# The shared expert's quarters in another order, three weight buffers and three rounded experts in a layer of RWKV attention and mixture of experts

### What is the reference?

```python
x = x + attn(_layernorm(x))          # k, v, r = mixes of x and its predecessor @ W; scan over time; @ W_output
flat = _layernorm(x)                 # per core: 2048 tokens x 1024
probs = softmax(flat @ router_w + router_bias)
top_w, top_i = top_k(probs, 2)       # normalised: combine (tokens x 16)
routed = combine[:, 15:16] * flat
for e in range(15):
    y = silu(flat @ expert_gate_w[e]) * (flat @ expert_up_w[e]) @ expert_down_w[e]   # 1024 -> 512 -> 1024
    routed = routed + combine[:, e:e + 1] * y
gate = causal_conv(flat, conv_w)     # 3 taps, 1024 -> 512
shared = silu(gate) * (flat @ shared_up_w) @ shared_down_w
x = x + shared + routed
```

### What does the change do?

The shared expert begins with quarters 2 and 3, whose turned rows stay on chip: quarter 2 in ln2T, quarter 3 in lnT, which the attention no longer needs by then. l2T_d and its stores and loads are gone. For quarters 0 and 1, which now run between experts 0 to 7, rows are loaded from ln2_d into two small buffers (l2r), turned by TensorE ("ts") and copied to ln2T and lnT by ScalarE and VectorE. The shared down products of quarters 0 and 1 run in pairs within experts 4, 5, 8 and 9. In the attention's last quarter, output products and layernorm of the quarter before come up to two units earlier.

Three weight buffers (0, 1, 2) take turns from the start of the expert stage, with a fourth when the shared weights are done with; all of expert 0 is asked for at attention unit 24, expert 1 and the first piece of expert 2 at the end of the attention. Only experts 4, 7 and 10 are rounded ahead, all 9 pieces during the attention. Refills of a buffer's pieces 1 and 2 are issued one expert later than before, after the wait on the buffer's user. To make room, xgT and hE have one buffer in place of two, the output tiles (ysb) five in place of six, and the last four x1 tiles lie in other places, loaded later.

```diff
-BUF = [0, 1, 0, 1, 0, 1, 0, 1, 0, 1, 2, 0, 3, 1, 2]
-CASTED = (3, 5, 7, 9, 11, 13)
-CAST_UNITS = [n for n in range(6, 24) if n % 3 != 2]
-NY = 6
+BUF = [0, 1, 2, 0, 1, 2, 0, 1, 2, 3, 0, 1, 2, 3, 0]
+CASTED = (4, 7, 10)
+CAST_UNITS = range(7, 24, 2)
+NY = 5
+WO_LAST = {1: [(0, 0), (0, 1)], 2: [(1, 0)], 3: [(1, 1)], 4: [(2, 0), (2, 1)], 5: [(3, 0)], 6: [(3, 1)]}
+LN2_AT = {4: 0, 5: 1, 6: 2}
+LN2_LAST = {3: 0, 5: 1, 6: 2, 7: 3}
...
-           ("g", s(1, 0)), ("rk", 3), ("u", s(1, 0)), ("sd", 0),
-           ("g", s(1, 1)), ("sd", 1), ("u", s(1, 1)), ("sd", 2), ("idx", 0),
-           ("g", s(1, 2)), ("sd", 3), ("u", s(1, 2)), ("g", s(1, 3)), ("u", s(1, 3)), ("T", 0)]
...
+           ("g", s(3, 0)), ("rk", 3), ("u", s(3, 0)), ("sd", 8),
+           ("g", s(3, 1)), ("sd", 9), ("u", s(3, 1)), ("sd", 10), ("idx", 0),
+           ("g", s(3, 2)), ("sd", 11), ("ts", 0), ("u", s(3, 2)), ("ts", 1),
+           ("g", s(3, 3)), ("ts", 2), ("u", s(3, 3)), ("ts", 3), ("T", 0)]
     for e in range(NE):
         for ic in range(ICC):
             out += [("g", (("E", e), ic)), ("u", (("E", e), ic))]
             if e == 0:
-                out.append(("sd", 4 + ic))
-            if e == 8:
-                out += [("sd", 8 + 2 * ic), ("sd", 9 + 2 * ic)]
+                out.append(("sd", 12 + ic))
+            if e in (1, 2) and ic in (1, 3):
+                out.append(("ts", 4 + 2 * (e - 1) + ic // 2))
+            if e in (4, 5, 8, 9) and ic == 1:
+                n = 2 * (e - 4) if e < 8 else 2 * (e - 6)
+                out += [("sd", n), ("sd", n + 1)]
         if e < 8:
-            out += [("g", s(2 + e // 4, e % 4)), ("u", s(2 + e // 4, e % 4))]
+            out += [("g", s(e // 4, e % 4)), ("u", s(e // 4, e % 4))]
...
+            def turn_shared(g):
+                m = l2r_no[("ts", g)]
+                t.wait_ge(s_l2r[m % 2], 16 * (m // 2 + 1))
+                b = turn_bank("ts", g)
+                for kc in range(CC):
+                    mm = t.transpose(pt[b][:, kc, :], l2r[m % 2][:, 128 * kc:128 * (kc + 1)], EYE)
+                PE(mm, f"ts{g}")
...
             def land2(g):
...
                 if i == 0 and c >= 1:
-                    s_.wait_ge(s_l2T[c - 1], 16 * 4)
-                    s_.wait_ge(s_pe, MS(f"t:lg{c - 1}"))
...
                 if n == 24:
-                    expert_w(0, 0)
+                    for p in range(3):
+                        expert_w(0, p)
...
-                elif what == "u" and a[0][0] == "S" and m < len(pieces):
-                    g_.wait_ge(s_pe, MS(f"t:u{gn[a]}"))
-                    to_bf16(m)
-                    m += 1
                 if what == "dn":
-                    for e, p in w_next("u", (("E", a), 1)) + w_next("u", (("E", a), 3)) + w_next("dn", a):
+                    for e, p in w_next("u", (("E", a), 1)):
                         expert_w(e, p)
+                elif what == "u" and a[0][0] == "E" and a[0][1] >= 1 and a[1] % 2 == 1:
+                    e = a[0][1] - 1
+                    for e, p in w_next("u", (("E", e), 3)) if a[1] == 1 else w_next("dn", e):
+                        expert_w(e, p)
```

More of the change, by code:

```diff
@@ L138, in build_one @@
     EV = [place(f"EV{i}", [128, 2, 512], F32)[0] for i in range(2)]
-    x1r2, o_sg = place("x1r2", [128, C], F32)
+    x1r2, o_x2 = place("x1r2", [128, C], F32)
     x1r = [x1r0, x1r1, x1r2]
@@ L172, in build_one @@
     assert pos[0] <= 212863, pos[0]
-    w_off = [o_m0, o_m1, o_a, o_a + 24576]
-    wt = [place(f"wt{j}", [128, 3 * 4096], BF16, w_off[j])[0] for j in range(NW)]
+    wt0, _ = place("wt0", [128, 3 * 4096], BF16, o_m0)
+    w_off = [[o_m0, o_m0 + 8192, o_m0 + 16384], [o_m1, o_m1 + 8192, o_m1 + 16384],
+             [o_a + 40960, o_b, o_b + 8192], [o_a, o_a + 8192, o_a + 16384]]
+    wt = [[place(f"wt{j}_{p}", [128, 4096], BF16, w_off[j][p])[0] for p in range(3)] for j in range(NW)]
     cwS = [place(f"cwS{ic}", [128, 24, 128], BF16, o_a + 6144 * ic)[0] for ic in range(ICC)]
@@ L177, in build_one @@
     suS, _ = place("suS", [128, ICC, CC, 128], BF16, o_a + 24576)
[L178 to L181, removed]
+    sdS, _ = place("sdS", [128, ICC, C], BF16, o_a + 32768)
     hS = [place(f"hS{j}", [128, ICC, 512], BF16, o_y0 + 4096 * j)[0] for j in range(2)]
-    hE = [place(f"hE{j}", [128, ICC, CAP], BF16, o_y1 + 2560 * j)[0] for j in range(2)]
@@ L184, in build_one @@
[L184 to L190, removed]
+    hE, _ = place("hE", [128, ICC, CAP], BF16, o_y1)
@@ new lines, in build_one @@
+    tabS, _ = place("tabS", [128, NCOL, 2], F32, o_y1 + 2560)
+    idxS, _ = place("idxS", [128, NCOL], I32, o_y1 + 3072)
+    l2r = [place(f"l2r{j}", [128, C], BF16, o_y1 + 4096 + 2048 * j)[0] for j in range(2)]
+    xg = [place("xg0", [128, NTT, C], BF16, o_x + 4096)[0], place("xg1", [128, NTT, C], BF16, o_x1)[0]]
+    xgT, _ = place("xgT", [128, CC, CAP], BF16, o_x1 + 6144)
+    ysb = [place(f"ysb{j}", [128, C], F32, o)[0] for j, o in enumerate((o_t, o_t + 4096, o_t + 8192, o_x, o_x2))]
+    sg = [place(f"sg{j}", [128, 512], F32, o_t + 12288 + 2048 * j)[0] for j in range(2)]
@@ L213, in lns, with l2dst @@
     def lns(q):
-        return ln2T if q == S_LAST else lnS[q % 2]
+        return ln2T if q % 2 == 0 else lnT
+    def l2dst(g):
+        return lnT if g >= 12 else ln2T
     def xsrc(g):
@@ L232, in build_one @@
             gn[a] = len(gn)
+        if what == "T":
+            for j in range(NTT):
+                turn_no[("T", a * NTT + j)] = len(turn_no)
+        if what == "ts":
+            turn_no[("ts", a)] = len(turn_no)
+        if what in ("ts", "sd"):
+            l2r_no[(what, a)] = len(l2r_no)
+    turns = list(turn_no)
+    l2rs = list(l2r_no)
     with ExitStack() as st:
@@ L275, in w_free @@
             if f is None:
[L276 to L279, removed]
+                if BUF[e] == 3:
+                    eng.wait_ge(s_pe, MS(f"t:u{gn[(('S', 1), ICC - 1)]}"))
+                elif BUF[e] == 2 and p > 0:
+                    eng.wait_ge(s_pe, MS("t:wo15_1"))
+                else:
                     eng.wait_ge(s_pe, MS("t:r23" if BUF[e] == 0 else "t:r31"))
[L281 to L284, removed]
             elif p < 2:
@@ L290, in w_next @@
         def w_next(what, a):
-            if what == "u" and a == (("S", S_LAST), ICC - 1):
-                return [(BUF.index(2), p) for p in range(3)]
-            if what == "sd" and a == NT - 1:
+            if what == "u" and a == (("S", 1), ICC - 1):
                 return [(BUF.index(3), p) for p in range(3)]
@@ L302, in w_next, with turned @@
             return [(f, p) for f in range(e + 1, NE) if BUF[f] == BUF[e]][0:1]
+        def turned(eng, what, a):
+            if turn_no[(what, a)] % 2 == 0:
+                eng.wait_ge(s_sc, MS(f"s:x{what}{a}"))
+            else:
+                eng.wait_ge(s_dv, MS(f"v:x{what}{a}"))
         def acc_no(what, a):
@@ L432, in gate @@
                 if kind == "S":
-                    if q == 0:
+                    if q == 2:
                         t.wait_ge(s_cw[ic], 16)
-                    if ic == 0 and q < S_LAST:
-                        t.wait_ge(s_ls[q % 2], 16 * (q // 2 + 1))
+                    if ic == 0 and q >= 2:
+                        t.wait_ge(s_sc, MS(f"s:l2t{4 * q + 3}"))
+                    elif ic == 0:
+                        t.wait_ge(s_sc, MS(f"s:halo{4 * q}"))
+                        for g in range(4 * q, 4 * q + 4):
+                            turned(t, "ts", g)
                     for kk in range(3):
@@ L442, in gate @@
                     if ic == 0:
-                        last = ytile(q, NTT - 1)
-                        t.wait_ge(s_sc, MS(f"s:xt{last - last % 2}"))
-                        t.wait_ge(s_dv, MS(f"v:xt{last - 1 + last % 2}"))
+                        for j in range(NTT):
+                            turned(t, "T", ytile(q, j))
                     if ic % 2 == 0:
@@ L448, in gate @@
                     for kc in range(CC):
-                        mm = t.matmul(ps[:, pg, 0:CAP], w_gu(q, ic, 0)[:, kc, :], xgT[q % 2][:, kc, :],
+                        mm = t.matmul(ps[:, pg, 0:CAP], w_gu(q, ic, 0)[:, kc, :], xgT[:, kc, :],
                                       start=(kc == 0), stop=(kc == CC - 1))
@@ L468, in up @@
                     else:
-                        mm = t.matmul(ps[:, pu, 0:CAP], w_gu(q, ic, 1)[:, kc, :], xgT[q % 2][:, kc, :],
+                        mm = t.matmul(ps[:, pu, 0:CAP], w_gu(q, ic, 1)[:, kc, :], xgT[:, kc, :],
                                       start=(kc == 0), stop=(kc == CC - 1))
@@ L495, in shared_down, with turn_bank @@
                 PE(mm, f"sd{g}")
+            def turn_bank(what, a):
+                k = turn_no[(what, a)]
+                if k == 0:
+                    t.wait_ge(s_dv, MS(f"v:rkf{S_LAST}"))
+                elif k == 1:
+                    t.wait_ge(s_sc, MS("s:l2t15"))
+                else:
+                    turned(t, *turns[k - 2])
+                return k % 2
             def turn_rows(e):
```

(91 more changed lines are left out.)

121 lines of the change are left out of this document (54 added, 67 removed).

### Where does the old version spend its time?

The page is one execution under the profiler, slowest core; times in us unless marked ns, Lnnn a source line. Parts: engine busy times, 40 slices in busy tenths (PEclk is TensorE's granted clock), DMA queues, the critical chain, the costliest instruction groups (busy, mean ns, idle before and its releaser), DMA issues.

```text
span 948.7 us, 12064 instructions; the slowest of 8 cores (934.0 to 948.7 us)
## 1 busy us (share of the span) xinstructions
PE 675.8 (71%) x3784; PEld 336.8 (35%) x3784; DVE 403.7 (43%) x701; ACT 322.1 (34%) x580; POOL 207.6 (22%) x258
## 2 busy tenths in 40 slices
PE   1586687679689844658567798989798237759880
PEld 1232243334234411224224354545454113426440
DVE  4889879959988803302111221212223012212220
ACT  4372476586545702635001121212222001212320
POOL 1000000000042320110413232323333022316131
PEclk9998799989889976879797899999999778969995
DMA  7778899996938999927989899998989989999963
GB/s 174 154 163 152 112 156 181 159 183 129 176 101 147 212 204 170 192 35 145 146 165 153 185 193 217 186 233 167 227 168 215 203 178 214 208 196 167 183 112 57
DMA packets 51651, 159.29 MB, mean 168 GB/s; under 512 B 18576, under 2 KB 21776, under 8 KB 43136
## 3 DMA queue, kind: packets, MB, share of 16 engines
q0 software_dynamic: 20896, 98.87, 64.2%
q1 hardware_dynamic: 28384, 55.40, 21.1%
q10 hardware_dynamic: 2304, 4.20, 1.3%
HBM read 174.92 MB, written 63.40 MB: 251 GB/s over the span
## 4 chain that ended last, share of the span: by engine, by line
DMA 36%; PE 24%; DVE 16%; issue 9%; ACT 6%; SPq 5%; POOL 2%; DVEq 0%; ACTq 0%; POOLq 0%
DMA wt<-ew 9%; DMA xg<-ln_d,idxS 7%; DMA l2r<-ln_d 6%; DMA out<-ysb,idxS 6%; PE ps L439 5%; PE ps L521 4%; PE ps L365 4%; PE ps L449 3%; DMA out<-x1r 3%; DVE mix L601 3%; DMA x1r<-x 3%; DVE mix L597 2%; DVE EV L632 2%; PE ps L469 2%; SPq L1151 2%
## 5 line engine op out<-in xcount | busy, mean ns | idle before, releaser
L365 PE MATMUL ps<-mix,wqkv 128*128 128x512 bf16 x768 | 185.9, 400 | 37.8 <-DVE mix L601 24.9
L916 ACT ACTIVATE sg<-ps 128x320 f32<-128x320 f32 (+1 forms) x76 | 35.8, 471 | 267.6 <-PE ps L449 167.0
L365 PEld LDWEIGHTS ps<-mix,wqkv 128*128 128x128 bf16 x768 | 76.2, 102 | 136.8 <-issue 60.7
L521 PE MATMUL ps<-wt,hE 128*128 128x512 bf16 (+1 forms) x360 | 91.9, 389 | 3.5 <-DVE hE L723 0.8
L397 PE MATMUL ps<-wo_sb,yT 128*128 128x512 bf16 x256 | 65.3, 405 | 35.3 <-DVE yT L608 17.8
L1061 POOL DMA_INDIRECT out<-ysb,idxS x45 | 69.4, 1542 | 92.2 <-ACT ysb L931 32.6
L449 PE MATMUL ps<-xgT,wt 128*128 128x320 bf16 x480 | 76.9, 304 | 11.8 <-DMA wt<-ew 10.6
L493 PE MATMUL ps<-sdS,hS 128*128 128x512 bf16 x128 | 39.9, 468 | 58.2 <-DVE ysb L730 58.2
L439 PE MATMUL ps<-lnS,cwS 128*128 128x512 bf16 x288 | 72.9, 415 | 6.6 <-DMA lnS<-l2T_d 6.6
L469 PE MATMUL ps<-xgT,wt 128*128 128x320 bf16 x480 | 75.3, 300 | 0.0
L723 DVE TENSOR_TENSOR hE<-sg,ps 128x320 bf16<-128x320 f32 x60 | 29.2, 487 | 105.7 <-PE ps L469 105.7
(11 more groups left out here) (134 smaller groups left out, 871.3 us busy)
## 6 DMA issues: line engine op xcount, KB each, us to landing
wt<-ew POOLq DMA_DIRECT2D x27, 1024.0 KB, 29.5
wb_d<-ew POOLq DMA_DIRECT2D x18, 1024.0 KB, 15.4
wt<-wb_d SPq DMA_DIRECT2D x18, 1024.0 KB, 20.7
out<-ysb POOLq DMA_DIRECT2D x16, 512.0 KB, 13.4
xr<-x SPq DMA_DIRECT2D x14, 512.0 KB, 8.3
x1r<-x SPq DMA_DIRECT2D x14, 512.0 KB, 12.6
wqkv<-wqkv POOLq DMA_DIRECT2D x8, 768.0 KB, 8.7
out<-x1r SPq DMA_DIRECT2D x12, 512.0 KB, 11.3
```

The lines of the kernel that those rows point to most:

```text
L365: mm = t.matmul(ps[:, bank, :], wqkv[:, d, b, kc, :], mix[s % 2][:, b, kc, :], start=(kc == 0), stop=(kc == CC - 1))
L521: mm = t.matmul(ps[0:w, 4 + h, :], hE[e % 2][:, kc, o:o + w], w_dn(e)[:, kc, 512 * h:512 * (h + 1)], start=(kc == 0), stop=(kc == ICC - 1))
L916: SC(s_.activation(sg[n % 2][:, 0:w], ps[:, 2 * (n % 2), 0:w], AF.Silu), f"si{n}")
```

### What were the times without the change?

| | |
|---|---|
| time, median of 3 runs | 954.99 us (953.51 to 971.27) |
| the profiled execution's own time | 950.63 us |
| its span on the slowest core (core 6) | 948.7 us |
| spans of the 8 cores | 934.0 to 948.7 us |
| TensorE busy | 675.8 us, 71% |
| VectorE, ScalarE, GpSimd busy | 403.7, 322.1, 207.6 us |
| moved by DMA | 159.29 MB, 168 GB/s |

### What was expected?

From 360 us on, transfers were taken to bound the kernel more than TensorE; 32 us less DMA time at 87% share meant about 37 us less time, so 918 us, range 890 to 950 us.

### Faster or slower?

New time over old: 0.9682, so faster.

| | before | after |
|---|---|---|
| time, median of 4 runs | 954.44 us (953.51 to 971.27) | 927.47 us (920.08 to 930.2) |
| the profiled execution's own time | 950.63 us | 927.51 us |
| its span on the slowest core | 948.7 us | 925.8 us (core 4) |
| start of the first expert's gate, median of the 8 cores | 497.5 us | 458.3 us |
| from there to the end, median of the 8 cores | 443.6 us | 453.6 us |

The ratio of after to before is 0.9682, with a 95% interval of 0.9629 to 0.9736: 3.2% faster. That ratio is taken over fast executions alone, as the chip has a slower state; the two medians by themselves give 0.972. The last two lines of times, read from the timelines of all eight cores of the profiled execution, say more than the total: the experts begin 39 us earlier, and 10 us of that are given back after they have begun.

What follows compares the result with a forecast made beforehand.

Steps and rivals of the forecast that it cites:

- The sum of 32 us less DMA time from 360 us on, taken as 37 us of time: From 360 us to the end, transfers removed less those added save 32 us of DMA time, about 37 us of time.
- Only transfers from 360 us on were counted: The DMA sum covers 360 us to the end, 589 us, with the two large queues busy 402 and 111 us.
- The time falls in proportion to that sum: From 360 us on, 32 us less DMA time at the present share of 87% gives about 37 us of time.
- The gain appears in TensorE's waits for the shared down product, the last yT and a turned tile: TensorE's waits of 58.2, 17.8 and 15.5 us are where the 37 us appear, not more gain; the last goes whole.
- Single buffers for xgT and hE cost little: Eight added transposes and single buffers for xgT and hE cost little, as TensorE's order keeps their users apart; no size given.
- The other side: TensorE held 8 us by each of eight row loads: Eight new row loads each hold TensorE 8 us, queue saves nothing: about 1,019 us; slower by over 2%, chance 0.09.

### Why was the prediction right, and where its sum was off?

The forecast was 918 us, 890 to 950, faster by over 2% with 0.70; measured were 927.47 us, 3.2% faster. The direction and the main argument hold, that the change earns by what it takes off the DMA engines; but all of the gain arose ahead of the experts, and part of it from transfers that the sum did not hold. The size was 37 us forecast and 27 us measured, and that these lie so close is in part luck: a gain left out and a loss not foreseen stood against each other.

**The main cause.** The first expert's gate starts at 458.3 us instead of 497.5 us (medians of the eight cores): 39 us, won ahead of the experts, mainly by two removals. The attention's last output product ends 21 us earlier (395.6 us for 417.0), and from there to the first expert it takes 62.8 us instead of 82.1.

- The second part is the six rounding transfers of the shared stage. Without them, and nothing else, the kernel before took 60.7 us there; its first expert started 33 us earlier in all, and its time fell by 1.3%.
- The first part hangs on the twelve stores of turned rows. With these alone put back into the kernel after, read by nobody and waited for by nobody, the last output product ended at 417.4 us, where it ended before, and the second part stayed at 63.6 us; the first expert started 21.6 us later and the ratio to before rose from 0.968 to 0.982. With ScalarE waiting for them too it started 24.5 us later, and nearly all of the gain was gone (0.996).

The two do not add up to 39 us, because the roundings alone also brought the last output product 12 us forward: there the two overlap. What the other changes ahead of the experts earn by themselves (output products and layernorm earlier, three roundings fewer in the attention, quarters 2 and 3 first) no run tells; with the stores back they earned nothing before the last output product. The granted clock from 380 to 430 us rose as well, from 0.88 to 0.97 as medians, so part of the gain may be TensorE running at a higher clock; no run parts that from the waits.

**What was given back.** From the first expert to the end the kernel takes 453.6 us instead of 443.6. Nine pieces that were rounded ahead are now converted while the experts run, on GpSimd's queue, which paid 5.92 us a MB, gathers and scatters included, where SyncE's queue paid 3.55. With six experts rounded again in the kernel after, this stretch was 22.6 us shorter, but the start 36 us later, as the attention's DMA share rose from 0.65 to 1.01 between 100 and 200 us (936.03 us in all). The third weight buffer, with the later issue of its refills, works against this loss: without both the stretch was 18.8 us longer and TensorE waited 35.4 us for weights, against none.

Point by point:

- *The sum of 32 us less DMA time from 360 us on, taken as 37 us of time.* The hardware queue's part was right (38 us less expected, 44 measured). The software queue's part is the term that was mis-sized: I had it rise by 6 us (six roundings out, nine pieces in, two moved ahead), and it rose by 25 us, from 402 to 426. Part of that is 2.05 MB more in the stretch, 12 us at the old price; part is a higher price, 5.92 us a MB over these 589 us against 5.74. The total was about 20 us less, not 32.
- *Only transfers from 360 us on were counted.* Of the twelve stores of turned rows three fall there; what the other nine cost before was put at nothing, and the twelve stores, put back alone, moved the end of the attention's last output product by 22 us.
- *The time falls in proportion to that sum.* This hid where the gain is made. The stretch is not one queue of work: ahead of the experts 39 us were won, and behind their start 10 us were lost. Two sums, one for each side of the first expert, would have shown both.
- *The gain appears in TensorE's waits for the shared down product, the last yT and a turned tile.* Half right. The wait for the last yT went from 17.8 to 12.2 us, and the 15.5 us behind the stored rows went as such, though other waits on landing turned tiles now come to 13.8 us. But the waits for output tiles did not shrink: the shared down product's 58.2 us became 33.3, and 22.7 at the expert's down product and 29.5 behind ScalarE's silu came beside them.
- *Single buffers for xgT and hE cost little.* Nothing in the trace speaks against it: TensorE's waits for hE are 0.8 us before and after, and those for the landing of xgT 11.1 us after, 11.9 before.
- *The other side: TensorE held 8 us by each of eight row loads.* It did not come. TensorE waited for those loads 13.9 us in three of eight cases. The loads of such rows landed in 7.9 us as the median from 360 us on, where two had held the kernel before for 21.90 and 15.15 us.

The twelve stores are 3.1 MB, some 12 us of DMA time at 3.7 us a MB (an estimate from the price of SyncE's queue before), yet cost 21.6 us. Why is seen at one place. A residual's 512 KB store, whose kind lands in 9.5 us as the median over the whole kernel after, took 32.9 us there at 292 us, with the DMA engines full (share 1.02 from 300 to 345 us), and 42.4 us with the twelve stores put back. A load waited for the store, and the last attention unit for the load; as medians of the eight cores that load came 21.7 us later with the stores, which is the whole of the delay. The Trainium skill, on its page DMA: Bandwidth & Descriptors (section Issuing engines are not separate DMA queues), says that transfers started by different engines run on the same 16 DMA engines and interleave. The trace agrees: SyncE's store stretched while GpSimd's queue held 80.0% of the engines' time and SyncE's own 18.8%. The Trainium skill, on the same page (section Specifications), gives 512 bytes as the least transfer for line rate. The removed stores wrote rows of 256 bytes (128 values in bf16), and the kernel's packets under 512 bytes fell from 18,576 to 6,032. No run here timed such packets against longer ones of the same bytes, so how much of the stores' cost is their packet size stays open; so does the split between the stores' traffic and their place in SyncE's queue, which together, on the slowest core, made the residual's store start 10 us later and land 9.5 us slower. SyncE's instruction that issues it lasted 10.8 to 11.6 us in place of 0.34.

### What carries over to other kernels?

Sum transfers for each stage by itself, on both sides of the point where the dependent work starts: here six to nine roundings cost 33 to 36 us ahead of the experts, and the straight loads in their place 16 to 23 us behind, and only the difference counts. Read a stage's DMA share before putting "free" transfers there; 0.65 on average was not room for nine more roundings. When TensorE waits on one thing in a stretch where the DMA engines are full, a larger buffer for that thing may only move the wait, as it did here from output tiles to gathered rows (2.6 us gained), or may earn its place, as the third weight buffer with its later refills did in the same stretch (18.8 us); only a run of each told which. And look at what stands behind a store: a store, the load that waits for it and the work that waits for the load made 21.6 us out of some 12 us of transfers.

### What was not expected of the hardware?

GpSimd's queue, with the transfers that convert f32 to bf16 and the gathers and scatters, cost 5.92 us of all 16 engines for a MB as counted at the queue, against 3.55 us on SyncE's queue in the same stretch. The 45 scatters into the output, the same in number and size, landed in 12.0 us as the median, against 8.1 us before; with the shared expert's additions they took from 6.2 to 30.1 us (6.2 to 37.0 before). And SyncE's instruction to issue one 512 KB store, 0.34 us long in the kernel after, lasted 10.8 to 11.6 us on the eight cores once stores of 256-byte rows stood before it in the program; why was not tested.
